# Last stage of a decoder block: rows quantised one batch at a time, begun inside the attention before it

## The edit

Rows are normalised and quantised one batch at a time. Batches 0 and 1 are done inside the attention, from its seventh pair on, and batch 2 in part. TensorE takes the transposes of batches 0 and 1 behind the last values and ahead of `out` of batch 2, and `up` of batch 0 behind the last `turn_out`, ahead of the last `out`. ScalarE loads its table one step earlier. The order of the small steps in the stage is new; gate and up halves take turns in three pairs of banks, gated halves in four buffers; the down scale is multiplied on GpSimd; transposes of odd batches have two banks of their own, and the last half is copied on VectorE. The buffers of the stage lie elsewhere in memory, so that they can be written while the attention runs.

```diff
@@ latent attention, scalar @@
+            if n == NPAIR - 1:
+                following.scalar(act, 0)
...
-        following.scalar(act)
+        following.scalar(act, 1)
         turned(NB - 1)
@@ latent attention, vector @@
+            if n >= NPAIR - 2:
+                following.vector(dve, n - NPAIR + 2)
             if n >= LAG:
                 heads_out((n - LAG) // 2, (n - LAG) % 2)
-        following.vector(dve, 0)
+        following.vector(dve, 2)
         heads_out(NB - 1, 0)
-        following.vector(dve, 1)
+        following.vector(dve, 3)
+        heads_out(NB - 1, 1)
         accumulate(NB - 2)
-        heads_out(NB - 1, 1)
-        following.vector(dve, 2)
+        following.vector(dve, 4)
         accumulate(NB - 1)
@@ latent attention, tensor @@
-            if n >= 5 and n % 2:
+            if n >= 5 and n % 2 and n < NPAIR + 1:
                 out((n - 5) // 2)
...
+        following.tensor(pe, 0)
+        out(NB - 2)
         turn_out(NB - 1)
+        following.tensor(pe, 1)
         out(NB - 1)
@@ feed-forward @@
-    pg, pu, po = [pg0, ps("pg1", [P, HALF])], [ps("pu0", [P, HALF]), pu1], [po0, po1]
-    ph = [ph0[:], tp[:].rearrange("p c t -> p (c t)")[:, 0:HK * P].rearrange("p (k t) -> p k t", k=HK)]
+    po = [bank[1][:, 0:D], bank[3][:, 0:D]]
+    places = [(bank[4], bank[6]), (bank[5], bank[2]), (bank[0], bank[3])]
+    place_of = (0, 1, 2, 0, 1, 0, 1, 0)
+    pg, pu = ([places[n][i] for n in place_of] for i in range(2))
+    ph_banks = [(bank[0][:].bitcast(BF16), tp[:].rearrange("p c t -> p (c t)")), (bank[5][:].bitcast(BF16), bank[2][:].bitcast(BF16))]
...
     def begin_vector(dve, n):
-        quantise_rows(dve, 0, n)
+        if n < 2:
+            quantise_rows(dve, 0, n)
+        elif n == 2:
+            quantise_rows(dve, 1, 0)
+            quantise_rows(dve, 0, 2)
+            quantise_rows(dve, 1, 1)
+        elif n == 3:
+            quantise_rows(dve, 1, 2)
+        else:
+            quantise_rows(dve, 2, 0)
+            product(dve, 0)
+            quantise_rows(dve, 2, 1)
+            product(dve, 1)
+    def begin_tensor(pe, n):
+        if n == 0:
+            turn_in(pe, 0)
+            turn_in(pe, 1)
+        else:
+            up(pe, 0)
+            up(pe, 1)
@@ feed-forward, scalar @@
-        turned_in(0)
         gate(0)
         gate(1)
-        turned_in(1)
+        turned_in(act, 2, 3)
+        turned_in(act, 3, 4)
+        gate(2)
         to_whole(0)
-        gate(2)
+        gate(3)
         to_whole(1)
         turned(0)
-        gate(3)
         to_whole(2)
@@ feed-forward, vector @@
-        product(0)
-        quantise_rows(dve, 1, 2)
-        product(1)
+        quantise_rows(dve, 3, 0)
+        quantise_rows(dve, 2, 2)
+        quantise_rows(dve, 3, 1)
+        quantise_rows(dve, 3, 2)
+        product(dve, 2)
+        product(dve, 3)
         scales(0)
+        product(dve, 4)
+        product(dve, 5)
         scales(1)
+        product(dve, 6)
+        product(dve, 7)
         quantise(0)
-        product(2)
         scales(2)
         quantise(1)
-        product(3)
         scales(3)
...
         quantise(2)
-        accumulate(0)
         dve.wait_ge(hround_last, 1)
         quantise(3)
-        for b in range(1, NB):
-            accumulate(b)
+        accumulate(0)
+        accumulate(1)
+        dve.wait_ge(ht_done, NU)
+        dve.tensor_scalar(ht[:, 1, HK:KI, :], ph[1][1], 1.0, None, ALU.mult).then_inc(hte_last, 1)
+        accumulate(2)
+        accumulate(3)
@@ feed-forward, tensor @@
-        turn_in(0)
-        up(0)
-        up(1)
-        turn_in(1)
-        up(2)
-        turn(0)
-        up(3)
+        up(pe, 2)
+        up(pe, 3)
+        turn_in(pe, 2)
+        up(pe, 4)
+        turn_in(pe, 3)
+        up(pe, 5)
+        up(pe, 6)
+        up(pe, 7)
+        turn(0)
         down(0)
         turn(1)
         down(1)
         turn(2)
+        turn(3)
         down(2)
-        turn(3)
         down(3)
```

More of the change, by code:

```diff
@@ L189 @@
 W_BASE = 142_592
+F_H = 175_392
 def due(i, first):
@@ L2318, in bitnet_ffn @@
     NWT = 3
+    NGS = 4
+    NU = 2 * NB
     WN = KD * FI
     sem = k.namer("f_")
-    spent, ahead_sb, sb = k.space(W_BASE + 6 * 4 * WN, "fw_"), k.space(F_WQ, "fq_"), k.space(0, "f_")
+    spent, ahead_sb, sb = k.space(W_BASE + 6 * 4 * WN, "fw_"), k.space(F_WQ, "fq_"), k.space(W_BASE, "f_")
     w_raw = [spent(f"w_raw{n}", [P, WN]) for n in range(2)] + [k.space(F_RAW2, "fr_")("w_raw2", [P, WN])]
@@ L2331, in bitnet_ffn @@
     ident_b = small("ident_b", [P, P], BF16)
-    ln = Norm(k, sb, sem, "ln")
+    ln = Norm(k, sb, sem, "ln", group=1)
     xn = sb("xn", [P, NB, D])
@@ L2338, in bitnet_ffn @@
     xt = sb("xt", [P, KD, CT], BF16)
-    gs = sb("gs", [P, 2, HALF])
-    h = sb("h", [P, NB, FI])
+    gs = sb("gs", [P, NGS, HALF])
     ha = sb("ha", [P, NB])
@@ L2345, in bitnet_ffn @@
     ht = sb("ht", [P, 2, KI, P], BF16)
+    h = k.space(F_H, "fh_")("h", [P, NB, FI])
     ps = k.banks("f_")
     HK = KI // 2
-    ph0, po0 = ps("ph", [P, HK, P], BF16), ps("po0", [P, D])
-    pu1, po1, pg0 = ps("pu1", [P, HALF]), ps("po1", [P, D]), ps("pg0", [P, HALF])
+    bank = [ps(n, [P, HALF]) for n in ("b0", "po0", "b2", "po1", "b4")]
     tp = ps("tp", [P, KD, CT], BF16)
-    pg, pu, po = [pg0, ps("pg1", [P, HALF])], [ps("pu0", [P, HALF]), pu1], [po0, po1]
-    ph = [ph0[:], tp[:].rearrange("p c t -> p (c t)")[:, 0:HK * P].rearrange("p (k t) -> p k t", k=HK)]
+    bank += [ps(n, [P, HALF]) for n in ("b6", "b7")]
+    po = [bank[1][:, 0:D], bank[3][:, 0:D]]
[3 more added lines that the diff above has]
+    ph_banks = [(bank[0][:].bitcast(BF16), tp[:].rearrange("p c t -> p (c t)")), (bank[5][:].bitcast(BF16), bank[2][:].bitcast(BF16))]
+    ph = [[a[:, 0:HK * P].rearrange("p (k t) -> p k t", k=HK) for a in pair] for pair in ph_banks]
     w_loaded, preset, abs_done, sum_done = [sem(f"w_loaded{n}") for n in range(NWT)], sem("preset"), sem("abs_done"), sem("sum_done")
@@ L2359, in bitnet_ffn @@
     wq_done, id_done = sem("wq_done"), sem("id_done")
-    xn_done, xa_done, xc_done, xs_done = sem("xn_done"), sem("xa_done"), sem("xc_done"), sem("xs_done")
+    x_step = sem("x_step")
     xg_done, xround_done, xq_done = sem("xg_done"), sem("xround_done"), sem("xq_done")
@@ L2365, in bitnet_ffn @@
     hround_done, hq_done, ht_done, hte_done = sem("hround_done"), sem("hq_done"), sem("ht_done"), sem("hte_done")
-    down_done, hround_last = sem("down_done"), sem("hround_last")
+    down_done, hround_last, hte_last, hg_done = sem("down_done"), sem("hround_last"), sem("hte_last"), sem("hg_done")
     k.means_step, k.means_steps = wstep, 1
@@ L2429, in bitnet_ffn, with quantise_rows @@
     ahead = Stage(ahead_sync, ahead_gpsimd, ahead_scalar, ahead_vector, ahead_tensor)
-    def quantise_rows(dve, p, n):
-        pair = slice(2 * p, 2 * p + 2)
+    def quantise_rows(dve, b, n):
+        own = slice(b, b + 1)
         if n == 0:
-            ln.group_statistics(dve, p, lambda b: res_tile(k, b), lambda b: dve.wait_ge(k.res_done["e"], b + 1))
+            ln.group_statistics(dve, b, lambda b: res_tile(k, b), lambda b: dve.wait_ge(k.res_done["e"], b + 1))
         if n == 1:
[L2439 to L2447, removed]
-        if n == 2:
[L2449 to L2454, removed]
@@ new lines, in quantise_rows @@
+            ln.wait(dve, b)
+            ln.apply(dve, xn[:, b, :], res_tile(k, b), b).then_inc(x_step, 1)
+            dve.wait_ge(x_step, 4 * b + 1)
+            dve.tensor_reduce(xa[:, own], xn[:, b, :], AX.X, ALU.max, apply_absolute_value=True).then_inc(x_step, 1)
+            dve.wait_ge(x_step, 4 * b + 2)
+            dve.tensor_scalar(xa[:, own], xa[:, own], 1e-5, 1.0 / QMAX, ALU.max, ALU.mult).then_inc(x_step, 1)
+            dve.wait_ge(x_step, 4 * b + 3)
+            dve.reciprocal(xs[:, own], xa[:, own]).then_inc(x_step, 1)
@@ L2455, in quantise_rows @@
+        if n == 2:
+            dve.wait_ge(x_step, 4 * b + 4)
+            dve.tensor_scalar(xn[:, b, :], xn[:, b, :], xs[:, own], ROUND, ALU.mult, ALU.add).then_inc(xround_done, 1)
+            dve.wait_ge(xround_done, b + 1)
+            dve.tensor_scalar(xq[:, b, :], xn[:, b, :], ROUND, QMAX, ALU.subtract, ALU.min).then_inc(xq_done, 1)
             dve.wait_ge(wq_done, NWT)
             for m in range(2):
-                last = dve.tensor_scalar(xg[:, pair, m], xa[:, pair], w_mean[:, m:m + 1], None, ALU.mult)
+                last = dve.tensor_scalar(xg[:, b, m:m + 1], xa[:, own], w_mean[:, m:m + 1], None, ALU.mult)
@@ L2458, in quantise_rows, with product @@
             last.then_inc(xg_done, 1)
-    def begin_gpsimd(pool):
[L2461 to L2466, removed]
-    def begin_vector(dve, n):
-        quantise_rows(dve, 0, n)
-    begin = Stage(None, begin_gpsimd, begin_scalar, begin_vector, None)
+    def product(dve, u):
+        b, i = u // 2, u % 2
+        dve.wait_ge(xg_done, b + 1)
+        dve.wait_ge(gs_done, u + 1)
```

(119 more changed lines are left out.)

## The program it belongs to

```python
x = x + _L1_xattn_ref(ctx_1024, _layernorm(x), ...)      # 8 heads of 64, keys and values of [ctx, latents]
x = x + _L1_ffn_ref(_layernorm(x), w_gate, w_up, w_down)

def _act_quant(x):                                       # per row
    scale = 127.0 / jnp.clip(jnp.max(jnp.abs(x), axis=-1, keepdims=True), 1e-05)
    return jnp.clip(jnp.round(x * scale), -128.0, 127.0) / scale
def _bitlinear(x, w):                                    # w: -1, 0 or 1 times its mean
    return jnp.einsum('bsi,oi->bso', _act_quant(x), _weight_quant(w))
def _L1_ffn_ref(x, w_gate, w_up, w_down):                # 256 -> 1024 -> 256
    gate = jax.nn.silu(_bitlinear(x, w_gate))
    up = _bitlinear(x, w_up)
    return _bitlinear(gate * up, w_down)
```

## Where the time went without the edit

| | |
|---|---|
| time, median of 3 | 441.37 us (439.83 to 441.38) |
| profiled execution: its own time | 440.21 us |
| its span, slowest core (7) | 438.5 us |
| spans of the eight cores | 417.7 to 438.5 us |
| PE / DVE / ACT / POOL busy over the span | 88% / 56% / 44% / 19% |

### Its profile

The page is one execution under the profiler, slowest core; times in us unless marked ns, Lnnn a source line. Parts: engine busy times, 40 slices in busy tenths (PEclk is TensorE's granted clock), DMA queues, the critical chain, the costliest instruction groups (busy, mean ns, idle before and its releaser), DMA issues.

```text
span 438.5 us, 6614 instructions; the slowest of 8 cores (417.7 to 438.5 us)
## 1 busy us (share of the span) xinstructions
PE 386.4 (88%) x2365; PEld 322.9 (74%) x2365; DVE 244.5 (56%) x608; ACT 194.0 (44%) x414; POOL 84.0 (19%) x122
## 2 busy tenths in 40 slices
PE   1999999998985897999999699999899896998773
PEld 1867777797774896998998477878898675887432
DVE  4684876464940533243241276687967775535594
ACT  3570067752520442243342128552544645663271
POOL 5560222110572000133301503020302000000000
PEclk9989999978996987899999979999999999999878
DMA  7939094001971089999971205000105100000001
GB/s 171 260 93 190 1 267 167 1 1 37 315 257 30 13 291 298 315 310 329 289 305 37 84 13 191 1 1 0 50 1 227 63 0 1 0 1 1 0 1 49
DMA packets 20148, 51.12 MB, mean 117 GB/s; under 512 B 4618, under 2 KB 11796, under 8 KB 17300
## 3 DMA queue, kind: packets, MB, share of 16 engines
q1 hardware_dynamic: 17108, 37.57, 28.2%
q0 software_dynamic: 3008, 13.14, 9.1%
HBM read 45.19 MB, written 5.51 MB: 116 GB/s over the span
## 4 chain that ended last, share of the span: by engine, by line
PE 41%; DMA 9%; issue 9%; DVE 8%; ACT 4%; POOL 3%; POOLq 0%; SPq 0%; DVEq 0%; ACTq 0%
PE c_p L1352 8%; DMA at_tile_w<-in_moe_w,cb_weight_row 5%; DMA at_tile_w<-in_moe_w 4%; PE c_pw L1404 3%; PE d_pj L114 3%; PE d_pj L116 2%; PE d_pj L115 2%; PE e_po L2249 2%; POOL moe_rows L1119 2%; PE e_sc L2219 2%; PE e_pj L114 2%; PE e_pj L115 2%; PE e_pj L116 2%; PE d_pkv L1810 1%; PE c_po L114 1%
## 5 line engine op out<-in xcount | busy, mean ns | idle before, releaser
L1352 PEld LDWEIGHTS c_p<-c_t,at_tile_w 128*128 128x128 f32 x384 | 49.2, 209 | 8.0 <-DMA at_tile_w<-in_moe_w 3.4
L1352 PE MATMUL c_p<-c_t,at_tile_w 128*128 128x128 f32 x384 | 50.0, 293 | 5.8 <-DMA at_tile_w<-in_moe_w 2.9
L1155 ACT ACTIVATE c_s<-c_p,ca_b 128x128 f32<-128x128 f32 (+2 forms) x42 | 14.9, 424 | 47.3 <-PE c_p L1352 30.9
L1283 DVE SCALAR_TENSOR_TENSOR cb_tg<-c_p,ca_b,c_s 128x128 f32<-128x128 f32 x32 | 9.0, 344 | 46.4 <-ACT c_s L1155 46.4
L1404 PE MATMUL c_pw<-at_tile_w,cb_tg 128*128 128x256 f32 x96 | 23.2, 385 | 0.7 <-DVE cb_tg L1283 0.7
L1283 DVE SCALAR_TENSOR_TENSOR cb_tg<-c_p,cb_b_spare,c_s 128x128 f32<-128x128 f32 x28 | 7.9, 344 | 26.6 <-ACT c_s L1155 26.6
L595 PEld LDWEIGHTS ab_po<-ab_v,ab_wt 128*128 128x128 f32 x128 | 17.5, 199 | 6.8 <-issue 6.6
L1404 PEld LDWEIGHTS c_pw<-at_tile_w,cb_tg 128*128 128x128 f32 x96 | 17.5, 193 | 3.1 <-DVE cb_tg L1283 1.1
L2102 ACT ACTIVATE el_pr<-e_sc,el_mx 128x256 f32<-128x256 f32 x32 | 12.6, 475 | 15.8 <-DVE el_mx L2128 15.8
L408 ACT ACTIVATE ab_late_pr<-ab_ring,ab_mx 128x128 f32<-128x128 f32 x64 | 18.3, 376 | 2.8 <-DVE ab_mx L486 2.8
L1130 POOL DMA_INDIRECT at_tile_w<-in_moe_w,cb_weight_row x6 | 5.6, 937 | 65.2 <-PE c_pw L1404 65.2
(11 more groups left out here) (432 smaller groups left out, 1063.8 us busy)
## 6 DMA issues: line engine op xcount, KB each, us to landing
at_tile_w<-in_moe_w SPq DMA_DIRECT2D x6, 1024.0 KB, 13.0
ca_raw<-in_moe_w SPq DMA_DIRECT2D x8, 512.0 KB, 12.3
wr_attn_raw<-in_attn_w SPq DMA_DIRECT2D x4, 1024.0 KB, 10.6
at_tile_w<-in_moe_w SPq DMA_DIRECT2D x6, 512.0 KB, 14.1
ct_tile_w<-in_moe_w SPq DMA_DIRECT2D x2, 1024.0 KB
moe_rows<-ca_xn SPq DMA_DIRECT2D x1, 1920.0 KB, 11.1
ca_xn<-moe_rows SPq DMA_DIRECT2D x15, 128.0 KB
moe_outs<-c_yrow SPq DMA_DIRECT2D x15, 128.0 KB
```

The source lines that it names most:

```text
L1155: last = act.activation(s1[u % 2][:, f], p1[u % 2][:, f], ACT.Silu, bias=bias(u, 0, n))
L1352: last = pe.matmul(to[:, block(i)], tile_w12[e % SLOT][:, n, c, block(i)], t[e % 2][:, c, :], start=c == 0, stop=c == KD - 1)
```

## On the chip

New time over old: 0.988, so faster.

The changed kernel takes 435.94 us (median of 5, 434.1 to 437.1), the one before 440.86 us (median of 5, 439.83 to 441.38). The ratio is 0.988 with a 95% interval of 0.985 to 0.991: 1.2% faster. The profiled execution took 434.1 us; its slowest core, 3, has a span of 432.4 us.

A forecast was written before the change was run, and what follows sets the result against it. The prediction took VectorE to bound the kernel's last stage. It summed 3.3 us before the row scales and 0.9 us in the tail to 4.2 us, taking 441.37 to 437.2 us, with a range of 434.8 to 440.2 us.

The forecast's parts named there:

- VectorE bounds the last stage: Last stage: VectorE sets the pace, busy 19.45 of 21.50 us from 409.20 to 430.70, TensorE 14.04, ScalarE 11.98.
- 3.3 us less between the last add and the row scales: Behind the last residual add: two products (1.41 us), about 2 us of pair work and some waits go, less small-operation costs.
- The last add at about the same moment: Attention's end: last projection stands behind first up products, but its eight products (3.40 us) lose a 0.84 us wait, clock higher.
- Some of VectorE's 2.05 us of waits between the last add and the last row quantisation closes: Stretch from 409.20 to 430.70: part of VectorE's 2.05 us of waits closes, counted within the 3.3 us.
- The tail: Kernel's end: last transposes no longer wait for batch 2's down product; own banks and a VectorE copy bring about 0.9 us.
- The way to the other side: TensorE stands at transposes until batch 1 is quantised; add 4 to 5 us later, half clock, 443 us; slower: 0.05.

The follow-up runs named there:

- one move alone: Kernel before, with only batch 2's projection behind the last values and last heads scaled before batch 2's add; end of a core 43.9 us, before 45.2.

## Afterwards

### Why the prediction was right in its sum, and where its steps were not

Times below are medians of the eight cores. They are counted from the start of a core's last exponential, an event ahead of all moved work, and the end of a core is the time from there to the end of its span.

The main cause: the kernel ends 4.5 us sooner (45.19 to 40.64 us) because VectorE, which sets the pace of the last stage, gets its work there earlier. Two reorderings do it. The larger is the order at the end of the attention: the projection of batch 2 now stands behind the last values, where TensorE had waited for the last heads, and the transposes of batches 0 and 1 with it. Undoing that order, in the kernel in which the early up products and VectorE's early part were already undone, cost 3.4 us (43.1 to 46.6). The other is VectorE's part of batch 2 and its first two products, done ahead of the last residual add: undoing that alone cost 2.5 us (40.6 to 43.1). The tail, which is what follows the last row quantisation, is worth 1.4 us: with the last transposes back behind the down product of batch 2 and both their copies on ScalarE the end came to 42.0 us. By subtraction, what is left (single batches in place of pairs, the banks, the order inside the stage) costs 2.8 us: 46.6 is 1.4 us above the 45.2 of before although it has the new tail. It shows between the last residual add and the first row maximum of the last stage (8.4 us before, 10.5 us in that run), but which of the three it is, and what part of it is the granted clock (0.97 before and 0.83 in that run, in the median), has no run of its own.

Point by point:

- The time. I gave 437.2 us with a range of 434.8 to 440.2; measured were 435.94 us. The sum was 4.2 us of gain; the medians differ by 4.9 (440.86 less 435.94), the ends of the cores by 4.5.
- VectorE bounds the last stage. Right: from the first row maximum on, the changed kernel's VectorE is busy 11.96 of 13.90 us, and where the first row maximum moved by 1.5, 2.4 and 3.6 us (one move alone, VectorE's part put back, the old order put back), the end moved by 1.3, 2.5 and 3.4 us.
- 3.3 us less between the last add and the row scales. Right in size: 8.50 us before on core 7, 5.00 after on core 3, of which 2.1 us are less work of VectorE (6.79 to 4.70) and 1.4 us fewer waits (1.71 to 0.30). The run with VectorE's part put back behind the add shows the cause: the same stretch is 8.7 us, and VectorE idles 3.46 us ahead of the add.
- The last add at about the same moment, since the projection loses its wait and gets a higher clock. The add came 0.9 us earlier, and my reason for it failed. I took the up products placed ahead of the projection to be what fills the wait and keeps the clock. With them put behind it, the wait of 0.84 us was back and the eight products still took 1.97 us, and the add came even sooner (12.9 us against 14.3). What mattered is the other move, which stands in the diff and which I had not priced: the projection of batch 2 behind the last values. With the old order TensorE waited 0.90 us for the last heads and 0.84 us for the copy, with 0.63 us of transposes between, and on 15 of 16 cores of the two kernels with that order (the one before, and the changed one with it put back) the granted clock fell about the start of the projection or under it, which took 2.94 to 3.75 us. With the new order it took 1.89 to 1.97 us on 46 of 48 cores of six kernels, and 2.27 us on two whose mean granted clock was 0.92 over the span. That move alone, in the old kernel, brought the projection from 3.4 to 1.97 us and the end from 45.2 to 43.9. Most of this 1.3 us seems to be the filled wait and not the clock: the one core with the old order and a projection of 1.97 us ended at 44.9 us, as its clock fell behind the add instead.
- Some of VectorE's 2.05 us of waits between the last add and the last row quantisation closes. This failed, and the give-back was missing from my sum. The waits are 2.24 us after (18.90 less 16.66 us); they moved behind the first row maximum, where they grew from 0.34 to 1.94 us. With its work early, TensorE waits for VectorE and ScalarE between the up products of the last stage, its granted clock there fell from 0.84 to 0.67, eight up products took 3.55 us (one start every 0.43 us), and VectorE waited 0.72 and 0.91 us for halves that ScalarE gates behind them. With 17 idle products, whose result nobody reads, put into those waits the granted clock was 1.00, the eight took 1.89 us (one start every 0.22 us) and the end came to 38.9 us: 1.8 us is what the lowered clock costs the changed kernel. The Trainium skill, page "TensorE: Matmul & The Clock Gate", section "What's actually happening", has it as "the default state is throttled, and activity releases the throttle"; the traces agree in so far as the granted clock rose from 0.67 to 1.00 when the waits were filled; yet a single wait of 0.84 us left the projection at 2.4 GHz. The same page, section "Wait — 56ns, not 53.3ns?", gives 426.7 and 215.7 ns from one product of 512 columns to the next at 1.2 and 2.4 GHz; the starts of these eight lie 426 to 427 ns apart (379 ns between the first two) and 215 to 216 ns apart, so the traces agree.
- The tail. I gave 0.9 us; the two slowest cores laid over each other show 0.83, the medians of eight cores 1.4 (4.8 to 3.4 us from the last quantisation to the last add), and the old tail put back cost 1.4. The mechanism was as said: the last transposes start 0.06 us behind the last quantisation in place of 1.64, and VectorE's copy (0.43 us) runs beside ScalarE's (0.60 us). The term was mis-sized because I read it on core 7 from the last quantisation on: an add of 0.48 us had moved across that mark, and four other cores had 5.3 to 6.3 us there where core 7 had 4.24.
- The way to the other side, TensorE standing at the transposes until VectorE had quantised batch 1, did not come about: the last projections follow with no listed wait, and the add was earlier, not 4 to 5 us later.

So the sum came out near although its terms did not all. By the medians of eight cores the gain is 0.9 us up to the last add (forecast 0), 3.1 us from there to the first row maximum (forecast 3.3), and 0.6 us behind it (forecast 0.9). The last of these is about what 1.4 us of the tail leave when 0.9 us are given back in the stretch in which the clock fell (12.9 to 13.8 us). That the first and the last offset each other was luck.

### What to carry to other kernels

When a later stage is bound by one engine, look in the stage before it for the wait of the engine that feeds it, and put ready work of the same queue there: moving one projection of 1.9 us into a wait of 0.9 us brought the next add 2.5 us forward, more than the wait, because the products behind it also ran at the higher clock; 1.3 us of it reached the end. Then look at what the faster start does to the feeding engine: once it waits more, its clock can fall, and the gain is partly paid back in the next stretch. Compare traces from an event ahead of all moved work when cores or runs differ by more than the change is worth.

### What the runs showed of the hardware that I had not expected

A wait of 0.84 us left TensorE's granted clock up (eight products of the projection in 1.97 us), while 0.90 and 0.84 us with 0.63 us of transposes between them brought the same eight to 3.58 us. Nor is the second sure: on one core of the kernel before the same two waits left the eight at 1.97 us, and its clock fell later. Whether there is a fixed rule behind this the runs don't settle.

Idle products were worth more than the 0.6 to 1.4 us that I had given: 17 products of 512 columns that nobody reads, all placed where TensorE waited, shortened the end of a core by 1.8 us, from 40.64 to 38.87, and delayed nothing that the trace shows; the first row maximum stood at 19.8 us with and without them. A shorter time of the whole kernel is not shown: its three executions took 431.5, 443.9 and 451.4 us.
